# Two heads on the two halves of TensorE's rows, queries in blocks of 32, and the split of the maxima on GpSimd

## The edit

Pass one and pass two read only their own head's rows: head hh of a pair sits at rows 64*hh, and its matmul has 48 rows (51 with the maxima) where it had 112 (118), which included zeroed rows of the other head. Query tiles with keys on a full reach (two of four in the first attention, three of four in the second) are scored in four blocks of 32 queries, each against 288 keys (160 in the causal one) that start at its own offset, so that the band lies at the same columns in each block; their mask is 32 columns at either end, added by one matmul per bank. The split of the maxima moves from VectorE to GpSimd, behind the first zeroing of the group before. The turn of the maxima moves from step 0 to step 2 of 8 (first attention) or 1 of 4 (second). Zeroing of the q and k rows is gone, and the hardware loop over sequences is unrolled.

```diff
@@ make_constants
+                for name, first, last, heads in (("edge_both", "col_ge", "col_le", 1), ("edge_causal", "col_gt", "col_le", 2)):
+                    for r in range(0, P, 32):
+                        own = slice(r, r + 32)
+                        for m in range(heads):
+                            step(pool.tensor_copy(C[name][own, m, 0, :], C[first][own, 0, own]))
+                            step(pool.tensor_copy(C[name][own, m, 1, :], C[last][own, 0, own]))
@@ window_attention
-    AT_MAX, AT_SUMS = 0, (4 if RU == 2 else 2)
+    AT_MAX, AT_SUMS = (2, 4) if RU == 2 else (1, 2)
+    REACH = 160 if causal else 288
...
@@ sync: load, then max_rows
-                sp.wait_ge(s_ones, 4)
                 for g in range(4):
                     load(0, g)
+                sp.wait_ge(s_ones, 1)
...
@@ gpsimd
-                pool.memset(ks[:, 0:2, :, :, :], 0.0).then_inc(s_ones, 1)
...
+                def split(q):
+                    step = Chain(pool, s_chain, q * 3)
+                    m, r, part = nmax[:, q % 2, :, :], nrest[:, q % 2, :, :], nparts[:, q % 2, :, :, :]
+                    pool.wait_ge(s_max, (q + 1) * U1)
+                    if q >= 2:
+                        pool.wait_ge(s_nt, q - 1)
+                    step(pool.tensor_copy(part[:, :, :, 0], m))
+                    step(pool.tensor_tensor(r, m, part[:, :, :, 0], ALU.subtract))
+                    step(pool.tensor_copy(part[:, :, :, 1], r))
+                    pool.tensor_tensor(part[:, :, :, 2], r, part[:, :, :, 1], ALU.subtract).then_inc(s_split, 1)
...
+                    for n in range(U2):
+                        select(q, n)
+                        if n == 0 and q + 1 < NQ:
+                            split(q + 1)
@@ tensor: pass one (unit m: one pair of heads, one bank each)
-                        pe.matmul(bank[:, m * W:m * W + (k1 - k0) * P], qs[0:MAX_ROW, g, 0, prl, i * P:(i + 1) * P],
-                                  ks[0:MAX_ROW, g, hh, prl, k0 * P:k1 * P], start=(m == 0), stop=False,
...
+                        if skewed[i]:
+                            for c in range(0, P, 32):
+                                for hh in range(2):
+                                    rows = slice(BOTH[hh], BOTH[hh] + ROWS)
+                                    pe.matmul(banks[hh][c:c + 32, j * W:j * W + REACH],
+                                              qs[rows, g, prl, i * P + c:i * P + c + 32],
+                                              ks[rows, g, prl, i * P + c - P:i * P + c - P + REACH],
+                                              start=(j == 0), stop=False, skip_group_check=True,
+                                              tile_position=(BOTH[hh], c))
+                        else:
+                            for hh in range(2):
+                                rows = slice(BOTH[hh], BOTH[hh] + ROWS)
+                                pe.matmul(banks[hh][:, j * W:j * W + (k1 - k0) * P],
+                                          qs[rows, g, prl, i * P:(i + 1) * P], ks[rows, g, prl, k0 * P:k1 * P],
...
+                        if skewed[i]:
+                            o = banks[hh].rearrange("p (m x s) -> p m x s", m=per1, x=2)[:, :, :, 0:32]
+                            mm = pe.matmul(o, C["ident_bf"][:, :], edge[:, :, :, :], start=False, stop=False,
@@ tensor: pass two
-                       ks[0:MAX_ROW + 6, g, hh, prl, k * P:(k + 1) * P],
-                       qs[0:MAX_ROW + 6, g, 0, prl, i0 * P:i0 * P + w], start=(m == 0), stop=False,
+                            rows = slice(BOTH[hh], BOTH[hh] + ROWS + 3)
+                            mm = pe.matmul(ps[:, 3 + (v + hh) % 3, j * W:j * W + w],
+                                           ks[rows, g, prl, k * P:(k + 1) * P],
+                                           qs[rows, g, prl, i0 * P:i0 * P + w], start=(j == 0), stop=False,
@@ tensor: order
+                        pass2(q, n)
+                        if q + 2 < NQ:
+                            pass1(q + 2, n)
...
+                        if n == AT_MAX and q + 1 < NQ:
+                            turn_max(q + 1)
@@ vector
-                dve.memset(ks[:, 2:4, :, :, :], 0.0).then_inc(s_ones, 1)
-                dve.memset(qs[:, :, :, :, :], 0.0).then_inc(s_ones, 1)
...
+                    w = REACH if skewed[i] else len(keys[i]) * P
```

More of the change, by code:

```diff
@@ L1285, in max_rows @@
                         hh, prl = hl // 2, hl % 2
[L1286 to L1297, removed]
-                sp.wait_ge(s_ones, 4)
+                        sp.dma_start(qs[BOTH[hh] + MAX_ROW:BOTH[hh] + MAX_ROW + 3, q % 4, prl, :],
+                                     nrow[3 * hl:3 * hl + 3, q % 2, :]).then_inc(s_mrow, 16)
+                    sp.wait_ge(s_mrow, q * 64 + 64)
                 for g in range(4):
                     load(0, g)
+                sp.wait_ge(s_ones, 1)
                 for hh in range(2):
[L1304 to L1310, removed]
+                    sp.dma_start(ks[BOTH[hh] + MAX_ROW:BOTH[hh] + MAX_ROW + 3, :, :, :].rearrange("r g p n -> r (g p n)"),
+                                 ones[:, :]).then_inc(s_one_rows, 16)
+                max_rows(0)
+                for q in range(NQ):
+                    if q + 1 < NQ:
+                        max_rows(q + 1)
+                    if q + 4 < NQ:
+                        sp.wait_ge(s_p2, (q + 1) * U2 * 2)
+                        load(q // 4 + 1, q % 4)
             @block.gpsimd
@@ new lines, in _ @@
+                split(0)
+                pool.wait_ge(s_vz, 1)
+                for q in range(2):
+                    copy_values(q)
+                for q in range(NQ):
+                    if q + 2 < NQ:
+                        if q >= 2:
+                            pool.wait_ge(s_pv, (q - 1) * 4)
+                        copy_values(q + 2)
+                    for n in range(U2):
+                        select(q, n)
+                        if n == 0 and q + 1 < NQ:
+                            split(q + 1)
@@ L1391, in pass2, with take_turn, pass1 @@
[L1391 to L1394, removed]
-                        if isinstance(q, int) and q == 0:
+                turn_free = None
+                def take_turn(sem, value):
+                    nonlocal turn_free
+                    if turn_free:
+                        pe.wait_ge(*turn_free)
+                    turn_free = (sem, value)
+                def pass1(q, m):
+                    i, prls = pairs1[m]
+                    g = q % 4
+                    if m == 0:
+                        pe.wait_ge(s_load[g], (q // 4 + 1) * 64)
+                    u = q * U1 + 2 * m
+                    if u >= 2:
+                        pe.wait_ge(s_max, u - 1)
+                    banks = [ps[:, (u + hh) % 3, :] for hh in range(2)]
+                    k0, k1 = keys[i][0][0], keys[i][-1][0] + 1
+                    for j, prl in enumerate(prls):
+                        if skewed[i]:
[12 more added lines that the diff above has]
+                                          qs[rows, g, prl, i * P:(i + 1) * P], ks[rows, g, prl, k0 * P:k1 * P],
+                                          start=(j == 0), stop=False, skip_group_check=True)
+                    for hh in range(2):
+                        if skewed[i]:
+                            o = banks[hh].rearrange("p (m x s) -> p m x s", m=per1, x=2)[:, :, :, 0:32]
+                            mm = pe.matmul(o, C["ident_bf"][:, :], edge[:, :, :, :], start=False, stop=False,
+                                           skip_group_check=True)
+                        else:
+                            for k, mask in keys[i]:
+                                if mask:
+                                    o = banks[hh].rearrange("p (m w) -> p m w", w=W)\
+                                        [:, :, (k - k0) * P:(k - k0 + 1) * P]
+                                    mm = pe.matmul(o, C["ident_bf"][:, :], C[mask][:, 0:per1, :], start=False,
+                                                   stop=False, skip_group_check=True)
+                        mm.then_inc(s_p1, 1)
@@ L1396, in pass2 @@
+                def pass2(q, n):
+                    k, prls = pairs2[n]
+                    g = q % 4
+                    if n == 0:
+                        pe.wait_ge(s_mrow, q * 64 + 64)
+                        if q == 0:
                             pe.wait_ge(s_one_rows, 32)
-                    j = (g * U2 + n) * 2 + hh
-                    used = (q * U2 + n) * 2 + hh + 1 - uses_since(j, 8 * U2)
-                    if not (isinstance(q, int) and used <= 0):
-                        pe.wait_ge(s_exp, used)
+                    v = (q * U2 + n) * 2
+                    if v >= 2:
+                        pe.wait_ge(s_exp, v - 1)
@@ L1409, in values @@
-                def values(q, g, k):
+                    for j, prl in enumerate(prls):
+                        for hh in range(2):
+                            rows = slice(BOTH[hh], BOTH[hh] + ROWS + 3)
```

(102 more changed lines are left out.)

240 lines of the change are left out of this document (73 added, 167 removed).

## The computation

```python
# local attention 1: |query - key| <= 128
q, k, v = (heads(Wq), heads(Wk), heads(Wv))          # head width 8
attn = jnp.einsum('bhqd,bhkd->bhqk', q, k) * SCALE
band = jnp.abs(idx[:, None] - idx[None, :]) <= WINDOW
attn = jax.nn.softmax(jnp.where(band[None, None], attn, -jnp.inf), axis=-1)
out = jnp.einsum('bhqk,bhkd->bhqd', attn, v).transpose(0, 2, 1, 3).reshape(B, S, D_MODEL)
return out @ Wo.T
# local attention 2: causal, blocks of 128 queries against the block before and their own
scores = jnp.einsum('bhnre,bhnse->bhnrs', qb, kc) / np.float32(np.sqrt(E))
band = (s >= r + 1) & (s <= r + W)                   # r: query, s: key, W = 128
attn = jax.nn.softmax(jnp.where(mask[None, None], scores, -1e30), axis=-1)
out = jnp.einsum('bhnrs,bhnse->bhnre', attn, vc)
```

## Where the time went without the edit

| what | value |
|---|---|
| median of three runs | 2161.95 us |
| profiled execution | span 2152.9 us; the time of that execution stands nowhere apart from the three runs, of which the lowest is 2154.03 us |
| TensorE busy, whole span | 1550.3 us (72%) |
| VectorE, ScalarE, GpSimd busy | 1149.8, 873.4, 894.5 us |
| stretch 240 to 540 us (first attention) | TensorE 290.67, VectorE 237.19, ScalarE 201.44, GpSimd 143.39 of 300 us, granted clock 1.00 |
| stretch 1250 to 1300 us (second attention) | TensorE 47.49, VectorE 35.41, ScalarE 30.80, GpSimd 27.09 of 50 us, granted clock 1.00 |
| GpSimd zeroing of one 128x512 tile (second attention) | 634 ns, x224 |
| first matmul of the first attention | starts at 209.75 us; VectorE's memset of its rows starts at 204.15 and takes 1.76 us |

### Profiler output for the unedited kernel

The page is one execution under the profiler, slowest core; times in us unless marked ns, Lnnn a source line. Parts: engine busy times, 40 slices in busy tenths (PEclk is TensorE's granted clock), DMA queues, the critical chain, the costliest instruction groups (busy, mean ns, idle before and its releaser), DMA issues. The chain is left out here.

```text
span 2152.9 us, 42219 instructions
## 1 busy us (share of the span) xinstructions
PE 1550.3 (72%) x11456; PEld 917.3 (43%) x11472; DVE 1149.8 (53%) x3365; ACT 873.4 (41%) x1849; POOL 894.5 (42%) x1434
## 2 busy tenths in 40 slices
PE   3964899999787227876167999988598796029774
PEld 1332455555333014544034666644365463025543
DVE  5555777777546691110646777737587404771110
ACT  2534566666544142111153666646254232043110
POOL 3532344444244036877014555530244010047775
PEclk9977999999898658888588999977799898559887
DMA  1007011111002002333262111105332002003333
GB/s 50 0 5 264 25 38 38 38 42 33 1 10 66 13 1 67 60 60 45 55 234 54 46 45 51 47 2 183 99 115 73 10 0 79 0 28 63 60 60 65
DMA packets 131099, 119.73 MB, mean 56 GB/s; under 512 B 16499, under 2 KB 118264, under 8 KB 130986
## 3 DMA queue, kind: packets, MB, share of 16 engines
q1 hardware_dynamic: 108490, 102.00, 15.2%
q0 software_dynamic: 22528, 16.79, 5.8%
HBM read 63.31 MB, written 56.62 MB: 56 GB/s over the span
## 5 line engine op out<-in xcount | busy, mean ns | idle before, releaser
L1575 DVE TENSOR_REDUCE attw_minus_max<-attw_banks 128x1 f32<-128x384 f32 (+1 forms) x512 | 222.3, 485 | 68.6 <-PE attw_banks L1387 62.3
L1540 ACT ACTIVATE attw_weights<-attw_banks 128x384 f32<-128x384 f32 (+1 forms) x512 | 196.1, 435 | 92.3 <-PE attw_banks L1403 92.1
L1347 POOL TENSOR_SCALAR_AFFINE_SELECT attw_weights<-attw_weights 128x256 f32<-128x256 f32 x384 | 149.8, 406 | 191.0 <-ACT attw_weights L1540 190.3
L1575 DVE TENSOR_REDUCE two_minus_max<-two_banks 128x2 f32<-128x512 f32 (+1 forms) x256 | 154.7, 622 | 80.4 <-PE two_banks L1387 72.2
L1347 POOL TENSOR_SCALAR_AFFINE_SELECT two_weights<-two_weights 128x512 f32<-128x512 f32 x224 | 137.3, 634 | 140.0 <-ACT two_weights L1540 140.0
L1381 PE MATMUL attw_banks<-attw_k_rows,attw_q_rows 112*128 112x384 bf16 (+1 forms) x512 | 156.4, 306 | 37.4 <-DMA attw_k_rows<-k_stack 32.1
L1540 ACT ACTIVATE two_weights<-two_banks 128x512 f32<-128x512 f32 (+1 forms) x256 | 138.2, 541 | 88.1 <-PE two_banks L1403 87.2
L1403 PE MATMUL attw_banks<-attw_q_rows,attw_k_rows 118*128 118x384 bf16 (+1 forms) x512 | 154.2, 305 | 7.5 <-DMA attw_q_rows<-attw_max_rows 4.5
L1381 PE MATMUL two_banks<-two_k_rows,two_q_rows 112*128 112x256 bf16 (+1 forms) x512 | 93.3, 264 | 24.9 <-DMA two_k_rows<-k_stack 23.6
L846 POOL DMA_INDIRECT acc_rows<-ffn1m_y,ffn1m_ids_added x64 | 100.3, 1567 | 21.9 <-issue 19.4
L846 POOL DMA_INDIRECT acc_rows<-ffn0m_y,ffn0m_ids_added x64 | 100.0, 1562 | 22.0 <-issue 19.1
(11 more groups left out here) (532 smaller groups left out, 3693.7 us busy)
## 6 DMA issues: line engine op xcount, KB each, us to landing
two_q_rows<-q_stack SPq DMA_DIRECT2D x128, 96.0 KB, 2.2
two_k_rows<-k_stack SPq DMA_DIRECT2D x128, 96.0 KB, 2.3
attw_q_rows<-q_stack SPq DMA_DIRECT2D x64, 96.0 KB, 2.2
attw_k_rows<-k_stack SPq DMA_DIRECT2D x64, 96.0 KB, 2.2
q_stack<-two_parts SPq DMA_DIRECT2D x16, 384.0 KB, 2.6
k_stack<-two_parts SPq DMA_DIRECT2D x16, 384.0 KB, 3.0
acc_rows<-all_x SPq DMA_DIRECT2D x2, 2048.0 KB, 9.3
ffn0m_w<-in_F SPq DMA_DIRECT2D x16, 256.0 KB, 3.1
```

Of the source, the lines that this page charges most:

```text
L1347: ins = pool.affine_select(out=o, in_=o, compare_op=ALU.is_ge, fill=0.0, base=base, pattern=[[0, per2], [over_q, P]], channel_multiplier=o ...
L1540: act.activation(pt[:, (g * U2 + n) % NB, hh * per1 * w:(hh + 1) * per1 * w] .rearrange("p (h w) -> p h w", w=w), src, ACT.Exp, scale=SCAL ...
L1575: dve.tensor_reduce(nmax[:, g % 2, i, at:at + per1], ps[:, (g * U1 + n) % 3, :].rearrange("p (m w) -> p m w", w=W)[:, :, 0:w], AXX, ALU.ma ...
```

## A guess before measuring

TensorE was taken to set the pace before, then a cycle over the maxima rows; 51 us gained in the first attention, 14 lost in the second, 15 gained elsewhere, 5 lost to constants: 47 us less, 2115 us, range 2065 to 2160.

## Timing with the edit

Run time went up by 1.6%.

The changed kernel takes 2197.47 us (median of four runs, 2186.68 to 2198.79) against 2161.34 us: a ratio of 1.0157, 95% interval 1.0128 to 1.0185. It is slower, by 1.6%. The profiled execution took 2198.79 us, its span is 2196.7 us with a mean granted clock of 0.802, against a span of 2152.9 us at 0.849 before.

The account below looks back on a forecast made before the run.

Parts of the forecast that it names:

- TensorE needs 5 to 6 us a group and stops being the bound: Both attentions: row halves run side by side, so TensorE falls to 5 to 6 us a group from 10.3 and 8.65.
- the 51 us expected of the first attention: First attention: gain of 32 x 1.6 = 51 us, with groups at 8.7 us where they took 10.3.
- VectorE's maxima shrink to about 450 and 490 ns, and VectorE and ScalarE come next, with 7.6 and 7.5 us a group in the first attention: VectorE's reductions shrink from 551 and 689 ns; after TensorE, VectorE and ScalarE come next, at 5 and 6 us in the second.
- In the second attention a cycle over the maxima rows takes about 9.1 us: Second attention: scores, exponentials, zeroing, split, turn, copy, DMAs and next scores sum to about 9.1 us, above 8.65 before.
- 14 us lost: Second attention: the longer cycle over the maxima rows loses 31 x 0.45 = 14 us.
- Earlier loads, no memsets and a shorter filling give 15 us, the constants cost 5: Outside the steady groups: 15 us gained by these three, 5 us lost to 24 small copies of constants.
- Waits lower the clock: Both attentions: waits lower TensorE's clock as elsewhere in the kernel (mean 0.849); part of the slower case, about 2185 us.
- the way to the other side: Both attentions at or above old pace, halves not overlapping, clock lowered: about 2185 us; slower by over 0.5% given 0.09.

## Afterwards

### Why the prediction was wrong

The forecast was 2115 us, 47 us faster; the kernel became 36 us slower, 2197.47 against 2161.34. The main cause is that TensorE was not relieved where it counted, and was clocked down. The first attention got 22.8 us longer. It opens at half clock, and its first five intervals between issues of maxima rows (one a group) take 86.25 us against 59.68, 26.6 more; the next 23, at full clock, take 242.65 us against 242.73, so no saving stands against it. The second attention got 20.5 us longer, by a longer cycle (8.95 us a group at full clock for 8.60) and a falling clock, in about equal parts. One placement, that of the split of the maxima on GpSimd, makes nearly all of the loss: with the split ahead of GpSimd's zeroings, and nothing else altered, the kernel took 2165.53 us, a ratio of 1.0019 to the kernel before.

- *TensorE needs 5 to 6 us a group and stops being the bound.* This step failed, and it carried the 51 us expected of the first attention. The side-by-side halves and blocks are real: two matmuls of 256 columns take 0.12 us together. But a group stayed at 10.39 us at full clock with TensorE busy 8.98 of them. With every fourth group, which is longer, the mean is 10.57 us, busy 9.26; in the kernel before it was 10.60, busy 10.28 (the forecast started from 10.3, two short groups). The sum counted columns only and left out the price of a change of tile shape, about 0.1 us: from 48-row halves to 128-row masks 0.21 us pass for 256 columns, where 0.11 passed before. By the order of the queue I count 24 such changes a group, 8 before; 16 more at 0.07 to 0.1 us are an estimated 1.1 to 1.6 us, against 2.9 us of columns saved (7040 at 2.4 GHz: 2560 in pass two, 2944 in pass one, 1536 in masks). About 1.0 us of the saving does leave TensorE's busy time, and comes back as idle time: TensorE stands 36.8 us in this stage for ScalarE's exponentials, 1.2 us a group, where the kernel before stood 2.9 in all. That time on the queue still sets the pace is shown in both directions: a needless matmul of 256 columns per pair added 0.83 us a group without new changes of shape and 1.69 with 12 more, and value matmuls cut by 1.26 us took off 1.16. Why the wait for ScalarE takes up the rest was not isolated; taking the pairs of pass two apart, so that ScalarE could be ahead, made a group longer (10.91 us). The Trainium skill, TensorEngine Tiling (Array Packing), section Key Properties, says that a change of tiling mode drains the engine, while another tile of the same mode does not; this trace agrees, with 0.21 against 0.12 us.
- *VectorE's maxima shrink to about 450 and 490 ns, and VectorE and ScalarE come next, with 7.6 and 7.5 us a group in the first attention.* The sizes were right (453 and 486 ns; 6.9 and 7.05 us busy a group). Neither became the bound by its own work, though TensorE now waits for ScalarE.
- *In the second attention a cycle over the maxima rows takes about 9.1 us.* Right: 8.95 us at full clock, whatever work TensorE had; it was the same with pass one doubled and with the blocks undone. With split and turn both early, 7.04 us, and the whole second attention took 242.7 us where the kernel before took 292.3. So the saving on TensorE is there to be had in this attention, and the cycle hid it. What the forecast lacked is the fall of the clock: it had 14 us lost, and the stage lost 20.5.
- *Earlier loads, no memsets and a shorter filling give 15 us, the constants cost 5.* Close, and then eaten. The copies put the kernel's first matmul 6.4 us later (37.02 against 30.67 us). From there to the first attention 4.6 us were won, 3.8 between the attentions, and 3.4 and 3.5 from a stage's first matmul to the first issue of maxima rows. But the interval behind that issue takes 26.56 us for 17.07 in the first attention and 18.38 for 15.88 in the second, at a clock of 0.50 and 0.59.
- *Waits lower the clock* stood only in the way to the other side. The clock fell, but not by idle time alone. The changed kernel came out of a filling in which TensorE was busy 4.41 of 8 us (6.53 in the kernel before), and then stayed at 0.50 with TensorE busy 14.56 of 14.89 us. Undoing the blocks brought every group after the first interval to 1.00 with TensorE busy 88% of the time, although each group at full clock took 0.36 us longer; that kernel took 2185.89 us, 28 us more than the kernel before on the same chip, where the changed kernel took 36 us more. Doubling pass one in the new shape did not lift the first attention. Adding a matmul on all rows or on 48 did not either. In the second attention, behind its first interval, the clock was 0.79 in the changed kernel, 0.94 with pass one doubled, 0.96 with the needless matmul on all rows and 0.82 with it on 48. So TensorE's busy share alone does not give the clock. What exactly lowers it stays open: moving split and turn early also freed the opening of the first attention from the half clock, in the one execution that was profiled, with the matmuls unaltered, and that execution ended the same attention at 0.50.

Two things were not run. One is the split early in both attentions with the turn early in the second alone; by the groups above (10.39 and 7.04 us) it would be the better placement. The other is the loop over sequences put back, so the share of unrolling is not known.

### What to carry to other kernels

Count TensorE's queue in changes of tile shape as well as in columns, and group matmuls of one shape: alternating 64-row halves, 32-column blocks and full-size masks gave back, by the estimate above, 1.1 to 1.6 of the 2.9 us a group that packing saved. When a helper step is moved to another engine, draw the whole cycle through its new neighbours: here four steps of 0.2 us behind 1.2 us of zeroing set the pace of a stage. A kernel that gives TensorE lighter work can lose the full clock while the engine looks busier; compare the granted clock group by group before reading busy shares.

### What the runs showed of the hardware

- The granted clock can stay at 0.50 with TensorE busy 50.00 of 50 us. With the pairs of pass two taken apart, the second attention stayed there through 29 groups on end (350.9 us).
- Less work made the kernel slower: with the value matmuls cut to a third or a half of their columns it took 2217.75 us (ratio 1.0274, where the changed kernel had 1.0157), as the mean clock fell from 0.802 to 0.721.
- Eight tiles of 48 rows by 32 columns run side by side: 1024 block matmuls of 320 ns each covered 44.0 us, 43 ns for 288 columns.
- A change of tile shape on TensorE cost 0.1 us in the trace, and 0.07 us each in the comparison of the two needless matmuls.
